# Node stages of a graph network rewritten as pipelines over batches, with residual products made where they are used and slab loads shared between SyncE and GpSimd

## The chip, the cores and the metric

The kernel runs on one core of a Trainium2 chip. The metric is the device time of one execution in microseconds (us); the median of the runs counts. TensorE is called PE here, VectorE DVE, ScalarE ACT, GpSimd Pool, SyncE SP.

## The reference

6250 nodes with 128 features and 100000 edges sorted by destination go through five graph layers: two attention layers, a max-message layer, an equivariant layer and a normalised layer. The part that matters here, cut down (the code is in NumPy style, `layernorm` without learned weights):

```
xl, xr = h @ Wl.T + bl, h @ Wr.T + br                     # attention layer, per node
e      = leaky_relu(xl[src] + xr[dst], 0.2) @ att         # per edge, and per node with itself
alpha  = exp(e - max over dst) / sum over dst
h_next = sum over dst(alpha * xl[src]) + h @ Wres.T + bias
# layer 1 takes relu(h_next of layer 0); after layer 2:
x1     = layernorm(x + h_next)
hidden = x1[src] @ W1[:128] + x1[dst] @ W1[128:256] + ew * W1[256] + b1   # max layer, per edge
m      = max over dst(relu(hidden) @ W2)
```

## The kernel before

The nodes are padded to 49 windows of 128, and seven windows make a batch. The edges are laid out in 832 tiles of 128, in 208 groups of four. `graph_layers` runs the stages one after the other, each in a block of its own, at whose end all engines meet: `prepare_schedule`, `prepare_tables`, then for each attention layer `attention_nodes` (an) and `attention_sweep` (as), then `max_nodes` (mn), `max_sweep` (ms), and six more stages that the change leaves as they are.

A sweep walks over the groups of edge tiles. Pool gathers the rows of the source nodes with 832 indirect DMAs (`gather_rows`, L499) into a ring of eight groups, so it may run 32 gathers ahead of PE. Before its groups, `attention_sweep` has a prologue over the batches: `right_b` makes the `xr` rows (L867) that DVE takes (L942) and SP stores, `both_b` (L875), the biased copy on ACT (L816), `own_leaky` (L949), `own_b` (L891) and `own_taken` (L969) make the score of each node with itself, and `skip_b` (L884), `skip_taken` (L957), an add of `x` (L963) and `skip_store` (L822) make the residual `res`, which goes to memory. The sweep leaves a slab (sum, denominator, running maximum) for each edge tile.

A node stage loads for each window the slab of its last tile. `load_last` (L517 to L522) reads seven tile numbers into SP's registers and issues seven DMAs. `self_coefficients` (L535 to L538) and `self_shares` (L543 to L546) join the slab with the node's own term. `attention_nodes(1)` then makes H with fourteen DVE operations for each batch (L610 with `res`, L614 with the slab), PE turns H (L683), ACT copies it into `hT` (L648, L649), PE multiplies it (L690), DVE adds the bias (L621, L622), ACT stores `xl` (L654). `turned` and `prod` have two buffers each in PSUM, and a helper sets PE's order:

```
def run_batches(stages):
    for step in range(NBATCH + max(lag for lag, _ in stages)):
        for lag, f in stages:
            if 0 <= step - lag < NBATCH:
                f(step - lag)
```

`max_nodes` handles one batch after the other: DVE's sums (L1179, L1183), `centre` (L1042 to L1047), a square root on ACT (L1200, while L1198 is an exponential, and both load ACT's table anew), `scale` (L1060 to L1064, L1055), PE's turn (L1070) and product with both halves of W1 (L1216), and DVE's fourteen copies and bias adds (L1166, L1167). SP stores x1, `ha` and `hb`.

## Time and profile before

| what | us |
|---|---|
| median of 3 runs (lowest, highest) | 6387.11 (6384.45, 6397.83) |
| profiled execution, its span | 6381.99, 6380.2 |
| `prepare_tables` | 78 to 185 |
| `attention_nodes(0)` | 185 to 214 |
| `attention_sweep(0)`: prologue, groups | 214 to 272, 272 to 1318 |
| `attention_nodes(1)` | 1322 to 1421 |
| `attention_sweep(1)`: prologue, groups | 1421 to 1488, 1488 to 2534 |
| `max_nodes` | 2537 to 2698 |
| `max_sweep` | 2698 to 3773 |
| the six stages after it | 3773 to 6380 |

The stage boundaries are read from the first and last instructions of each block, and all times count from the start of the span. Over the span PE is busy 72%, DVE 68%, Pool 64% and ACT 40%, but these are averages over stages with different limits, so what a change of one stage is worth has to be read from that stage.

### The profile page before, as it was taken

What the parts mean: (1) busy time and instruction counts of PE and PEld (TensorE: products, weight loads), DVE (VectorE), ACT (ScalarE), POOL (GpSimd) and SP (SyncE); (2) the same over time, 40 slices, a digit from 0 to 9 for tenths busy, and PEclk for the clock granted to TensorE, in tenths of its full rate; (3) what the DMA queues carried; (4) which work ended last, traced back from release to release, by engine and by line L of the source; (5) the groups of instructions that cost most, each with busy time, mean ns of one, the idle gap of its engine ahead of it and who ended that gap; (6) DMA issues with size and microseconds to landing.
All of it is one profiled execution on the core that took longest, in us unless ns stands there. A gap on an engine that the chain in (4) does not pass through costs nothing. (4 is left out here: it accounts for less than half of the span.)

```text
span 6380.2 us, 136110 instructions
## 1 busy us (share of the span) xinstructions
PE 4577.5 (72%) x27831; PEld 3700.9 (58%) x27831; DVE 4361.0 (68%) x15515; ACT 2578.7 (40%) x7165; POOL 4086.9 (64%) x4237
## 2 busy tenths in 40 slices
PE   1788888848888887389999865999999734444442
PEld 0677777747777776277777753766666533333332
DVE  5477777746777776688898874877777654444447
ACT  0266665614666665122222222888888510000000
POOL 1377777715777775077777741777777437777772
PEclk9899999969999999599999987999999855555555
DMA  4698888857888887499999963555555544555543
GB/s 123 169 217 209 209 209 209 209 140 199 211 209 210 209 210 179 126 255 260 262 263 261 260 174 87 150 153 153 153 155 154 144 120 105 106 106 106 106 106 79
DMA packets 1396365, 1110.76 MB, mean 174 GB/s; under 512 B 175829, under 2 KB 1220887, under 8 KB 1396005
## 3 DMA queue, kind: packets, MB, share of 16 engines
q1 hardware_dynamic: 823813, 532.94, 32.2%
q0 software_dynamic: 135360, 280.21, 20.0%
q10 hardware_dynamic: 437040, 296.02, 17.0%
q8 instruction: 42, 0.69, 0.0%
q14 instruction: 110, 0.90, 0.0%
HBM read 726.80 MB, written 390.99 MB: 175 GB/s over the span
## 5 line engine op out<-in xcount | busy, mean ns | idle before, releaser
L499 POOL DMA_INDIRECT as_rows<-xl,src x1664 | 1590.9, 956 | 743.2 <-issue 505.7
L499 POOL DMA_INDIRECT ms_rows<-ha,src x832 | 796.6, 957 | 440.1 <-issue 251.5
L499 POOL DMA_INDIRECT es_rows<-sv,src x832 | 814.5, 979 | 253.5 <-issue 252.0
L499 POOL DMA_INDIRECT ns_rows<-xd,src x832 | 787.2, 946 | 285.7 <-issue 253.2
L909 PE MATMUL as_banks<-ident,as_rows 128*128 128x128 f32 x3328 | 680.4, 287 | 314.8 <-DMA as_rows<-xl,src 290.2
L2074 PE MATMUL ns_total<-ns_rows,ns_pick 128*128 128x129 f32 x1664 | 430.1, 439 | 640.5 <-DMA ns_rows<-xd,src 637.9
L2074 PEld LDWEIGHTS ns_total<-ns_rows,ns_pick 128*128 128x128 f32 x1664 | 372.6, 329 | 697.9 <-DVE ns_pick L2086 455.6
L909 PEld LDWEIGHTS as_banks<-ident,as_rows 128*128 128x128 f32 x3328 | 512.2, 194 | 376.1 <-issue 355.4
L2086 DVE TENSOR_SCALAR ns_pick<-iota_f,dstrel 128x128 f32<-128x128 f32 x832 | 264.7, 319 | 570.9 <-PE ns_total L2074 570.8
L910 PE MATMUL as_banks<-as_hot_t,as_xr 128*128 128x128 f32 x3328 | 653.9, 279 | 0.0
L985 DVE SCALAR_TENSOR_TENSOR as_leaky<-as_banks,as_leaky 128x512 f32<-128x512 f32 x416 | 287.6, 691 | 483.5 <-ACT as_leaky L840 466.5
L1026 DVE SCALAR_TENSOR_TENSOR as_acc<-as_acc,as_rescale,as_banks 128x129 f32<-128x129 f32 x1664 | 578.9, 348 | 14.7 <-PE as_banks L930 10.5
L840 ACT ACTIVATE as_leaky<-as_banks 128x512 f32<-128x512 f32 x416 | 248.4, 597 | 810.9 <-PE as_banks L910 783.2
L930 PEld LDWEIGHTS as_banks<-as_rows,as_weight 128*128 128x128 f32 x3328 | 438.5, 192 | 209.8 <-issue 199.9
L1872 DVE SCALAR_TENSOR_TENSOR es_acc<-es_acc,same,es_total 128x256 f32<-128x256 f32 x832 | 393.9, 473 | 211.0 <-PE es_total L1816 210.1
L858 ACT ACTIVATE as_weight_t<-as_masked,as_minus_max 128x128 f32<-128x128 f32 x1664 | 527.6, 396 | 0.0
L910 PEld LDWEIGHTS as_banks<-as_hot_t,as_xr 128*128 128x128 f32 x3328 | 514.7, 195 | 0.0
L1076 ACT ACTIVATE nn_prod_inT<-nn_turned 128x512 f32<-128x512 f32 x7 | 4.2, 597 | 1113.1 <-PE nn_turned L1070 1113.1
L930 PE MATMUL as_banks<-as_rows,as_weight 128*128 128x129 f32 x3328 | 441.6, 275 | 10.9 <-DVE as_acc L1026 10.9
L916 PE MATMUL as_banks<-as_leaky,as_att_all 128*128 128x512 f32 x832 | 428.3, 597 | 0.0
L993 DVE CUSTOM_DVE_ANT_0 as_masked<-as_banks,as_masked 128x128 f32<-128x128 f32 x1664 | 385.0, 287 | 63.0 <-PE as_banks L916 57.1
L1320 ACT ACTIVATE ms_hidden<-ms_hidden_ps 128x512 f32<-128x512 f32 x208 | 124.2, 597 | 685.0 <-PE ms_hidden_ps L1348 559.0
(343 smaller groups left out, 10794.2 us busy)
## 6 DMA issues: line engine op xcount, KB each, us to landing
slab_att<-as_acc ACTq DMA_DIRECT2D x416, 260.0 KB
as_xr<-xr SPq DMA_DIRECT2D x1664, 64.0 KB
as_dst_row<-dst_rows SPq DMA_DIRECT2D x416, 256.0 KB
slab_equi<-es_acc SPq DMA_DIRECT2D x208, 512.0 KB
slab_max<-ms_acc ACTq DMA_DIRECT2D x208, 258.0 KB
slab_norm<-ns_acc SPq DMA_DIRECT2D x208, 258.0 KB, 3.4
ms_dst_row<-dst_rows ACTq DMA_DIRECT2D x208, 256.0 KB
ms_seg_row<-seg_rows ACTq DMA_DIRECT2D x208, 256.0 KB
```

Of the source, the lines that this page charges most:

```text
L499: pool.indirect_dma_start(out=rows[:, q, j, 0:width], out_offset=None, in_=table, in_offset=bass.IndirectOffsetOnAxis(ap=t.src[:, n:n + 1] ...
L858: last = act.activation(weight_t[:, q % 2, j, :], masked[:, q % 2, j, :], ACT.Exp, bias=minus_max[:, q % 4, j:j + 1])
L909: pe.matmul(out, rows[:, q, j, 0:D], t.ident[:, :], start=True, stop=False, skip_group_check=True)
L910: last = pe.matmul(out, xr[:, q % 4, j, :], hot_t[:, q % 4, j, :], start=False, stop=True, skip_group_check=True)
L916: pe.matmul(score[:, q % 2].rearrange("p j e -> p (j e)"), att_all[:, :], leaky[:, q % 2, :], start=True, stop=True).then_inc(s_score, 1)
L930: last = pe.matmul(total[:, j // 2, (j % 2) * C:(j % 2 + 1) * C], weight[:, q % 2, j, :], rows[:, q, j, :], start=True, stop=True)
L985: dve.scalar_tensor_tensor(out=leaky[:, q % 2, :], in0=z[:, q % 2, :], scalar=0.2, in1=leaky[:, q % 2, :], op0=ALU.mult, op1=ALU.add).then ...
L993: last = dve.tensor_tensor_reduce(masked[:, q % 2, j, :], score[:, q % 2, j, :], masked[:, q % 2, j, :], 1.0, -BIG, ALU.add, ALU.max, tile ...
L1026: dve.scalar_tensor_tensor(out=acc[:, q % 4, j, 0:C], in0=before, scalar=rescale[:, q % 4, j:j + 1], in1=total[:, j // 2, (j % 2) * C:(j % ...
L1872: dve.scalar_tensor_tensor(out=acc[:, q % 4, j, :], in0=before, scalar=t.same[:, bass.ds(g * GROUP + j, 1)], in1=total[:, j, :], op0=ALU.m ...
L2074: last = pe.matmul(total[:, q % 2, j // 2, (j % 2) * C:(j % 2 + 1) * C], pick[:, q % 2, j, :], rows[:, q, j, :], start=True, stop=True)
L2086: dve.tensor_scalar(pick[:, q % 2, j, :], t.iota_f[:, :], t.dstrel[:, bass.ds(g * GROUP + j, 1)], None, ALU.is_equal).then_inc(s_pick, 1)
```

## The change

It has five parts.

1. In `prepare_tables` the edge rows `dst_rows` and `seg_rows` are stored as bf16, and the sweeps load them so. One cast more (`rel_b`) and four bias operations stand on DVE.
2. `attention_nodes`, for both layers, gives up one of the two PSUM buffers of `turned` and `prod`; PE does the turn of a batch and then the products of that batch. For layer 1 PE makes the residual product (`skips`) into a double-buffered PSUM tile that L610's successor reads, ACT loads no `res`, and of the seven slabs of a batch SP loads four and Pool three.
3. `attention_sweep`'s prologue loses `skip_b`, `skip_taken`, the add of `x`, the loads of `x` and the store of `res`. `out_r` has four buffers.
4. `max_nodes` is a pipeline of batches on all engines. Own row, residual and `x` are summed by PE in PSUM (21 matmuls for a batch), DVE makes the moments with bn_stats, Pool makes the reciprocal root by Newton steps, ACT scales and normalises. Slab loads are shared between SP and Pool.
5. The product with the second half of W1 (`hb`) moves to a new prologue of `max_sweep`.

The core of the diff (the removed bodies of `skip_b`, `skip_taken` and of the old `max_nodes` are left out; the kernel above has them):

```diff
+    t.dst_rows = dram("dst_rows", [TABLE, P], BF16)
+    t.seg_rows = dram("seg_rows", [TABLE, P], BF16)
...
-    t.res = [dram(f"res{i}", [NPAD, D]) for i in range(2)]
...
+                    step(dve.tensor_tensor(t.att_bias[i][:, 0, :], t.att_bias[i][:, 0, :], t.att_bias[i][:, 2, :], ALU.add))
+                    step(dve.tensor_tensor(t.att_bias[i][:, 1, :], t.att_bias[i][:, 1, :], t.att_bias[i][:, 2, :], ALU.subtract))
...
+                step(dve.tensor_copy(rel_b[:, :, :], rel[:, :, :]))
...
+def load_last(nc, eng, engine, t, b, windows, slab, out, sem):
+    first = b * BATCH + windows.start
     _, tiles = nc.values_load_multi_w_load_instructions(
...
+        t.last_tile[0:1, first:first + windows.stop - windows.start], engines=[engine], min_val=0, max_val=TILES - 1)
+    for tile, w in zip(tiles, range(windows.start, windows.stop)):
+        eng.dma_start(out[:, w, :], slab[bass.ds(tile, 1)].rearrange("w p d -> p (w d)")).then_inc(sem, 16)
...
+        turned = ctx.enter_context(nc.psum_tensor(f"an{layer}_turned", [P, 2, 512], F32))
+        prod = ctx.enter_context(nc.psum_tensor(f"an{layer}_prod", [P, 2, 512], F32))
+        skip = ctx.enter_context(nc.psum_tensor(f"an{layer}_skip", [P, 2, 2, 512], F32))
...
+            @block.gpsimd
+            def _(pool):
+                if layer == 1:
+                    for b in range(NBATCH):
+                        load_last(nc, pool, mybir.EngineType.Pool, t, b, slice(4, BATCH), t.slab_att[0], acc[:, b], s_slab_rest[b])
...
+                    dve.wait_ge(s_skip, b + 1)
                     for w in range(BATCH):
                         last = dve.scalar_tensor_tensor(out=H[:, b % 2, w, :], in0=own_row[:, b, w, :], scalar=own[:, b % 2, 1, w:w + 1],
-                                                        in1=res[:, b, w, :], op0=ALU.mult, op1=ALU.add)
+                                                        in1=skip[:, b % 2, w // 4, (w % 4) * P:(w % 4 + 1) * P], op0=ALU.mult, op1=ALU.add)
...
-                        act.dma_start(res[:, b], node_batch(t.res[0], b)).then_inc(s_in[b], 16)
...
+                def skips(b):
+                    wait(pe, s_h, b - 1)
+                    for w in range(BATCH):
+                        last = pe.matmul(skip[:, b % 2, w // 4, (w % 4) * P:(w % 4 + 1) * P], t.hT[:, b * BATCH + w, :],
+                                         t.att_wt[0][:, 2, :], start=True, stop=True)
+                    last.then_inc(s_skip, 1)
...
-                    wait(pe, s_ht, b - 1)
+                    wait(pe, s_ht, b)
...
-                    wait(pe, s_xl, b - 1)
+                    wait(pe, s_xl, b)
...
-                run_batches([(0, turn), (1, products)])
+                if layer == 1:
+                    skips(0)
+                for b in range(NBATCH):
+                    if layer == 1 and b + 1 < NBATCH:
+                        skips(b + 1)
+                    turn(b)
+                    products(b)
...
+        out_r = sb("out_r", [P, 4, BATCH, D])
...
-                run_batches([(0, both_b), (0, skip_b), (1, own_b)])
+                run_batches([(0, both_b), (1, own_b)])
...
-                run_batches([(0, own_leaky_b), (0, skip_taken), (1, own_taken)])
+                run_batches([(0, own_leaky_b), (1, own_taken)])
...
+def layer_moments(dve, step, y, stats, moments, norm, s_moments):
+    var, root, half = (norm[:, i, :] for i in range(3))
+    for w in range(BATCH):
+        last = dve.bn_stats(stats[:, w, :], y[:, w, :])
+    step(last)
+    for w in range(BATCH):
+        last = dve.bn_aggr(moments[:, w, :], stats[:, w, :])
+    step(last)
+    step(dve.tensor_scalar(var, moments[:, :, 1], EPS, None, ALU.add))
+    step(dve.tensor_scalar(half.bitcast(I32), var.bitcast(I32), 1, None, ALU.logical_shift_right))
+    dve.tensor_scalar(root.bitcast(I32), half.bitcast(I32), -1.0, float(0x5f3759df), ALU.mult, ALU.add).then_inc(s_moments, 1)
+def newton_root(pool, step, norm, mean, s_norm):
+    var, root, half, tmp, shift = (norm[:, i, :] for i in range(5))
+    step(pool.tensor_scalar(half, var, -0.5, None, ALU.mult))
+    for _ in range(3):
+        step(pool.tensor_tensor(tmp, root, root, ALU.mult))
+        step(pool.tensor_tensor(tmp, tmp, half, ALU.mult))
+        step(pool.tensor_scalar(tmp, tmp, 1.5, None, ALU.add))
+        step(pool.tensor_tensor(root, root, tmp, ALU.mult))
+    step(pool.tensor_scalar(tmp, mean, -1.0, None, ALU.mult))
+    pool.tensor_tensor(shift, tmp, root, ALU.mult).then_inc(s_norm, 1)
...
+        acc = sb("acc", [P, 5, BATCH, D + 2])
...
+                def slabs(b):
+                    wait(pool, s_y, b - 4)
+                    load_last(nc, pool, mybir.EngineType.Pool, t, b, slice(4, BATCH), t.slab_att[1], acc[:, b % 5], s_slab_rest[b % 5])
+                def roots(b):
+                    p = b % 2
+                    pool.wait_ge(s_moments, b + 1)
+                    newton_root(pool, step, norm[:, p], moments[:, p, :, 0], s_norm)
+                run_batches([(4, roots), (0, slabs)])
...
+                def inputs(b):
+                    wait(sp, s_scaled, b - 2)
+                    wait(sp, s_base, b - 2)
+                    sp.dma_start(own_row[:, b % 3], node_batch(t.xl[1], b)).then_inc(s_in[b % 3], 16)
+                    sp.dma_start(x[:, b % 3], node_batch(t.x_pad, b)).then_inc(s_in[b % 3], 16)
...
+                def sums(b):
                     p = b % 2
...
+                    dve.wait_ge(s_base, b + 1)
+                    wait(dve, s_x1, b - 1)
                     for w in range(BATCH):
...
+                        last = dve.scalar_tensor_tensor(out=y[:, p, w, :], in0=acc[:, b % 5, w, 0:D], scalar=own[:, b % 3, 0, w:w + 1],
+                                                        in1=base[:, p, w // 4, (w % 4) * P:(w % 4 + 1) * P], op0=ALU.mult, op1=ALU.add)
+                    last.then_inc(s_y, 1)
+                    dve.wait_ge(s_y, b + 1)
+                    layer_moments(dve, step, y[:, p], stats[:, p], moments[:, p], norm[:, p], s_moments)
+                run_batches([(1, shares), (0, parts), (2, sums)])
...
+                run_batches([(1, scale), (0, exps), (3, copies), (2, normalised), (4, taken)])
...
+                def bases(b):
+                    p = b % 2
+                    pe.wait_ge(s_scaled, b + 1)
+                    wait(pe, s_y, b - 1)
+                    for w in range(BATCH):
+                        out = base[:, p, w // 4, (w % 4) * P:(w % 4 + 1) * P]
+                        pe.matmul(out, t.hT[:, b * BATCH + w, :], t.att_wt[1][:, 2, :], start=True, stop=False, skip_group_check=True)
+                        pe.matmul(out, t.ident[:, :], x[:, b % 3, w, :], start=False, stop=False, skip_group_check=True)
+                        last = pe.matmul(out, t.ident[:, :], scaled[:, b % 2, w, :], start=False, stop=True, skip_group_check=True)
+                    last.then_inc(s_base, 1)
+                run_batches([(4, products), (3, turn), (1, bases)])
...
+                for b in range(NBATCH):
+                    sp.wait_ge(s_base_taken, b + 1)
+                    sp.dma_start(node_batch(t.hb, b), out_b[:, b % 4]).then_inc(s_base_out[b % 4], 16)
+                for p in range(4):
+                    sp.wait_ge(s_base_out[p], 16 * ((NBATCH + 3 - p) // 4))
...
+                for b in range(NBATCH):
+                    wait(pe, s_base_taken, b - 3)
+                    for w in range(BATCH):
+                        last = pe.matmul(banks[:, 2 * (b % 4) + w // 4, (w % 4) * P:(w % 4 + 1) * P], t.hT[:, b * BATCH + w, :], W1b[:, :],
+                                         start=True, stop=True)
+                    last.then_inc(s_base, 1)
+                pe.wait_ge(s_base_taken, NBATCH)
...
+                for b in range(NBATCH):
+                    dve.wait_ge(s_base, b + 1)
+                    wait(dve, s_base_out[b % 4], 16 * (b // 4))
+                    k = 2 * (b % 4)
+                    dve.tensor_tensor(out_b[:, b % 4, 0:4, :], banks[:, k, :].rearrange("p (w n) -> p w n", n=P), bcast_mid(t.b1_row[:, :], 4), ALU.add)
+                    dve.tensor_tensor(out_b[:, b % 4, 4:7, :], banks[:, k + 1, 0:3 * P].rearrange("p (w n) -> p w n", n=P),
+                                      bcast_mid(t.b1_row[:, :], 3), ALU.add).then_inc(s_base_taken, 1)```

On PE in `attention_nodes(0)` (an_turned and an_prod are the PSUM tiles of the turn and of the product) the rows stood before like this, from the first turn on:

```order
L683 MATMUL an_turned<-ident,an_H 128x128 x14
L690 MATMUL an_prod<-att_wt,hT 128x128 x7
L683 MATMUL an_turned<-ident,an_H 128x128 x7
L690 MATMUL an_prod<-att_wt,hT 128x128 x7
L683 MATMUL an_turned<-ident,an_H 128x128 x7
```

And now, at the same place:

```order
L705 MATMUL an_turned<-ident,an_H 128x128 x7
L712 MATMUL an_prod<-att_wt,hT 128x128 x7
L705 MATMUL an_turned<-ident,an_H 128x128 x7
L712 MATMUL an_prod<-att_wt,hT 128x128 x7
L705 MATMUL an_turned<-ident,an_H 128x128 x7
```

Two turns stood ahead of the first product, so that a turn always lay between the turn of a batch and its product; now the product follows its own turn.

On PE in `attention_nodes(1)`, where an_skip is the new residual product, the order now is this (before, it was that of `attention_nodes(0)`):

```order
L692 MATMUL an_skip<-att_wt,hT 128x128 x14
L705 MATMUL an_turned<-ident,an_H 128x128 x7
L712 MATMUL an_prod<-att_wt,hT 128x128 x7
L692 MATMUL an_skip<-att_wt,hT 128x128 x7
L705 MATMUL an_turned<-ident,an_H 128x128 x7
L712 MATMUL an_prod<-att_wt,hT 128x128 x7
```

The residual of the next batch stands ahead of the turn of this one.

On DVE in `max_nodes`, one batch before (mn_y is the sum that is normalised, mn_stats its moments, mn_O the product on its way out):

```order
L1179 SCALAR_TENSOR_TENSOR mn_y<-mn_own_row,mn_own,mn_res 128x128 x7
L1183 SCALAR_TENSOR_TENSOR mn_y<-mn_acc,mn_own,mn_y 128x128 x7
L1042 TENSOR_REDUCE mn_stats<-mn_y 128x7
L1043 TENSOR_SCALAR mn_stats<-mn_stats 128x7
L1044 TENSOR_TENSOR mn_y<-mn_y,mn_stats 128x896
L1045 TENSOR_TENSOR mn_square<-mn_y 128x896
L1046 TENSOR_REDUCE mn_stats<-mn_square 128x7
L1047 TENSOR_SCALAR mn_stats<-mn_stats 128x7
L1166 COPY mn_O<-mn_prod 128x128
L1167 TENSOR_TENSOR mn_O<-mn_prod,mn_bias 128x128
```

And one batch now, from the shares of one batch to the shares of the next:

```order
L541 TENSOR_TENSOR mn_part<-mn_acc,ceiling 128x7
L542 TENSOR_TENSOR mn_rest<-mn_part,self_score 128x7
L543 TENSOR_TENSOR mn_part<-mn_part,mn_rest 128x7
L544 TENSOR_TENSOR mn_part<-self_score,mn_rest 128x7
L1212 SCALAR_TENSOR_TENSOR mn_y<-mn_acc,mn_own,mn_base 128x128 x7
L1056 BN_STATS mn_stats<-mn_y 128x6 x7
L1059 BN_AGGR mn_moments<-mn_stats 128x2 x7
L1061 TENSOR_SCALAR mn_norm<-mn_moments 128x7
L1062 TENSOR_SCALAR mn_norm<-mn_norm 128x7
L1063 TENSOR_SCALAR mn_norm<-mn_norm 128x7
L549 TENSOR_TENSOR mn_rest<-mn_acc,mn_own 128x7
L550 TENSOR_TENSOR mn_rest<-mn_rest,mn_own 128x7
```

The pair L1166 and L1167 stood seven times for a batch; these fourteen, one of the two sums and the wide operations of the moments have left DVE.

## Rows read from the trace of the kernel before

**Rows 1.** Busy us and (count) of each engine by stretch, then PEclk, DMA share, GB/s.

```profile
185.20:214.10 28.90, 17.91 (x147) 17.50 (x147) 8.09 (x14) 8.13 (x15) 0.00 (x0) 0.80 0.79 224
214.10:271.30 57.20, 50.09 (x322) 42.10 (x322) 24.49 (x47) 8.10 (x14) 31.51 (x32) 0.91 0.63 183
1330.00:1431.00 101.00, 39.89 (x208) 37.94 (x209) 47.15 (x174) 8.12 (x21) 6.81 (x8) 0.60 0.51 131
2540.00:2697.00 157.00, 57.71 (x147) 39.58 (x147) 104.34 (x336) 26.51 (x41) 0.00 (x0) 0.57 0.44 124
```

**Rows 2.** Groups by line on Pool: busy us, mean ns, idle before and releasers.

```profile
L499 POOL DMA_INDIRECT as_rows<-xl,src x1664 | 1590.9, 956 | 743.2 <-issue 505.7 <-POOLq L552 162.7 <-PE as_banks L930 74.8
L499 POOL DMA_INDIRECT ns_rows<-xd,src x832 | 787.2, 946 | 285.7 <-issue 253.2 <-ACTq L2053 32.5
...
L250 POOL IOTA ps_tile_i<- 128x7 int32 x1 | 0.1, 135 | 0.0
```

**Rows 3.** Timeline, prologue of `attention_sweep(1)`: start, us, engine, line, operation, [idle <-releaser].

```profile
1443.02 1.09 DVE L963 TENSOR_TENSOR as_out_s<-as_out_s,as_x_in 128x896 f32<-128x896 f32 x1
...
1443.27 1.66 POOL L499 DMA_INDIRECT as_rows<-xl,src  x1 [0.30 <-issue]
```

**Rows 4.** Timeline of `attention_nodes(0)`.

```profile
194.91 0.93 PE L683 MATMUL an_turned<-ident,an_H 128*128 128x128 f32 x7
...
195.67 1.73 PE L690 MATMUL an_prod<-att_wt,hT 128*128 128x128 f32 x14
...
195.87 0.60 ACT L648 ACTIVATE hT<-an_turned 128x512 f32<-128x512 f32 x1 [1.35 <-PE an_turned L683]
...
197.23 0.93 PE L683 MATMUL an_turned<-ident,an_H 128*128 128x128 f32 x7
```

**Rows 5.** PE's timeline, prologue of `attention_sweep(0)`.

```profile
247.06 1.77 PE L875 MATMUL as_banks<-hT,att_wsum 128*128 128x512 f32 x4 [0.26 <-DVE self_score L969]
...
264.37 1.77 PE L875 MATMUL as_banks<-hT,att_wsum 128*128 128x512 f32 x4 [0.26 <-DVE self_score L969]
```

**Rows 6.** DVE in the cycle that begins at 247.06.

```profile
250.06 1.09 DVE L949 SCALAR_TENSOR_TENSOR as_own_leaky<-as_biased 128x896 f32<-128x896 f32 x1 [3.05 <-ACT as_biased L816]
```

**Rows 7.** PE's timeline, prologue of `attention_sweep(1)`.

```profile
1455.43 2.72 PE L875 MATMUL as_banks<-hT,att_wsum 128*128 128x512 f32 x4 [1.06 <-DVE self_score L969]
...
1477.49 3.35 PE L875 MATMUL as_banks<-hT,att_wsum 128*128 128x512 f32 x4 [1.69 <-DVE self_score L969]
```

**Rows 8.** Timeline of `attention_nodes(1)`.

```profile
1344.60 0.32 ACT L643 ACTIVATE an_own<-an_part 128x14 f32<-128x14 f32 x2 [33.08 <-issue]
...
1347.66 1.93 DVE L614 SCALAR_TENSOR_TENSOR an_H<-an_acc,an_own,an_H 128x128 f32<-128x128 f32 x7
...
1359.74 0.69 DVE L621 TENSOR_TENSOR an_xl<-an_prod,att_bias 128x512 f32<-128x512 f32 x1 [4.83 <-PE an_prod L690]
...
1366.28 1.76 PE L683 MATMUL an_turned<-ident,an_H 128*128 128x128 f32 x7 [6.58 <-DVE an_H L614]
...
1367.83 3.14 PE L690 MATMUL an_prod<-att_wt,hT 128*128 128x128 f32 x14
...
1407.47 1.93 DVE L614 SCALAR_TENSOR_TENSOR an_H<-an_acc,an_own,an_H 128x128 f32<-128x128 f32 x7
```

**Rows 9.** Timeline of `max_nodes`, and the first DMA of `max_sweep`.

```profile
2550.14 0.17 DVE L535 TENSOR_TENSOR mn_part<-mn_acc,ceiling 128x7 f32<-128x7 f32 x1 [17.07 <-DMA mn_own_row<-xl]
...
2563.29 0.16 DVE L535 TENSOR_TENSOR mn_part<-mn_acc,ceiling 128x7 f32<-128x7 f32 x1
...
2583.36 0.16 DVE L535 TENSOR_TENSOR mn_part<-mn_acc,ceiling 128x7 f32<-128x7 f32 x1
...
2697.97 0.32 SPq L1285 DMA_DIRECT2D ms_W1c<-in_L_gnn_W_dram  x1
```

**Rows 10.** Groups by line on DVE in `max_nodes`.

```profile
L1166 DVE COPY mn_O<-mn_prod 128x128 f32<-128x128 f32 x49 | 14.0, 286 | 11.5 <-PE mn_prod L1216 10.7
```

**Rows 11.** DVE's first one-hot of `max_sweep`.

```profile
2714.78 0.53 DVE L1378 TENSOR_SCALAR ms_hot_t<-ms_dst_row,iota_p 128x512 f32<-128x512 f32 x1 [11.44 <-DMA ms_hb<-hb]
```

More of the change, by code:

```diff
@@ L577, in attention_nodes @@
         s_own = sem("s_own")
+        s_skip = sem("s_skip")
         s_h = sem("s_h")
@@ L878, in both_b @@
                     last.then_inc(s_both, 1)
-                def skip_b(b):
-                    wait(pe, s_skip_taken, b - 1)
-                    pe.wait_ge(s_right_taken, NBATCH)
-                    for w in range(BATCH):
-                        last = pe.matmul(banks[:, 2 * (b % 2) + w // 4, (w % 4) * P:(w % 4 + 1) * P], t.hT[:, b * BATCH + w, :],
-                                         t.att_wt[layer][:, 2, :], start=True, stop=True)
-                    last.then_inc(s_skip, 1)
                 def own_b(b):
@@ L1117, in max_nodes, with _ @@
-        s_out = [sem(f"s_out{p}") for p in range(2)]
-        s_xout = [sem(f"s_xout{p}") for p in range(2)]
+        s_ha = sem("s_ha")
+        s_out = [sem(f"s_out{p}") for p in range(3)]
+        s_xout = [sem(f"s_xout{p}") for p in range(4)]
         with nc.Block() as block:
+            @block.gpsimd
+            def _(pool):
+                step = Chain(pool, s_pool)
+                def slabs(b):
[6 more added lines that the diff above has]
+                run_batches([(4, roots), (0, slabs)])
@@ L1141, in _ @@
[L1141 to L1153 removed]
+                    slabs(b)
@@ new lines, in _ @@
+                    inputs(b)
+                slabs(3)
+                for b in range(3, NBATCH):
+                    inputs(b)
+                    if b + 1 < NBATCH:
+                        slabs(b + 1)
+                    out(b - 3)
+                for b in range(NBATCH - 3, NBATCH):
+                    out(b)
+                sp.dma_start(t.b1_row[:, :], row(b1)).then_inc(s_b1, 16)
+                for p in range(4):
+                    sp.wait_ge(s_xout[p], 16 * ((NBATCH + 3 - p) // 4))
@@ L1155, in _ @@
+                for p in range(3):
+                    sp.wait_ge(s_out[p], 16 * ((NBATCH + 2 - p) // 3))
+                sp.wait_ge(s_b1, 16)
             @block.vector
@@ L1157, in _, with parts, shares @@
                 step = Chain(dve, s_dve)
-                dve.wait_ge(s_w, 32)
-                def products(b):
+                def parts(b):
+                    dve.wait_ge(s_slab[b % 5], 16 * 4 * (b // 5 + 1))
+                    dve.wait_ge(s_slab_rest[b % 5], 16 * (BATCH - 4) * (b // 5 + 1))
+                    wait(dve, s_own, b - 1)
+                    self_coefficients(dve, step, t, 1, b, acc[:, b % 5], part[:, b % 2], rest[:, b % 2], s_part)
+                def shares(b):
+                    dve.wait_ge(s_own, b + 1)
+                    self_shares(dve, step, acc[:, b % 5], own[:, b % 3], rest[:, b % 2])
+                    dve.engine_nop().then_inc(s_share, 1)
@@ L1194, in _, with scale @@
+                run_batches([(1, shares), (0, parts), (2, sums)])
             @block.scalar
             def _(act):
-                for b in range(NBATCH):
+                def scale(b):
+                    act.wait_ge(s_share, b + 1)
+                    act.wait_ge(s_in[b % 3], 32 * (b // 3 + 1))
+                    wait(act, s_base, b - 1)
+                    for w in range(BATCH):
+                        last = act.activation(scaled[:, b % 2, w, :], own_row[:, b % 3, w, :], ACT.Copy, scale=own[:, b % 3, 1, w:w + 1])
+                    last.then_inc(s_scaled, 1)
@@ L1201, in _, with copies, normalised @@
+                def copies(b):
                     act.wait_ge(s_turn, b + 1)
-                    wait(act, s_prod, b * BATCH)
-                    copy_batch(act, yT, turned).then_inc(s_yt, 1)
+                    copy_batch(act, t.hT[:, b * BATCH:(b + 1) * BATCH, :], turned).then_inc(s_xt, 1)
+                def normalised(b):
+                    p = b % 2
+                    act.wait_ge(s_norm, b + 1)
+                    wait(act, s_turn, b - 3)
+                    wait(act, s_xout[b % 4], 16 * (b // 4))
+                    for w in range(BATCH):
+                        last = act.activation(x1[:, b % 4, w, :], y[:, p, w, :], ACT.Identity, scale=norm[:, p, 1, w:w + 1], bias=norm[:, p, 4, w:w + 1])
+                    last.then_inc(s_x1, 1)
@@ L1208, in _ @@
[L1208 to L1217 removed]
+                pe.wait_ge(s_w, 16)
@@ new lines, in turn, with products @@
+                def turn(b):
+                    pe.wait_ge(s_x1, b + 1)
+                    wait(pe, s_xt, b)
+                    turn_batch(pe, t, turned, x1[:, b % 4]).then_inc(s_turn, 1)
+                def products(b):
+                    pe.wait_ge(s_xt, b + 1)
+                    wait(pe, s_ha, b)
+                    for w in range(BATCH):
+                        last = pe.matmul(prod[:, w // 4, (w % 4) * P:(w % 4 + 1) * P], t.hT[:, b * BATCH + w, :], W[:, :], start=True, stop=True)
+                    last.then_inc(s_prod, 1)
```

253 lines of the change are left out of this document (91 added, 162 removed).

## The prediction

> **What bounds the kernel now.** I read the busy table by stretches first, then Pool's groups by line, then the timelines of the five places that the change touches, and the waits in them.
>
> Pool sets the pace of the attention sweeps. Its 1664 gathers there are busy for 1590.9 us and have 505.7 us of their own issue between them, together 1.26 us for a gather, or 1048 us for the 832 of a sweep [rows 2]. All that Pool waits for PE in both sweeps is 74.8 us [rows 2]: the ring of 32 gathers is full before the prologue lets PE take the first group. So nothing that only makes PE, DVE, ACT or the DMA queues lighter among the groups moves the end. What can move it are the node stages, where Pool stands still, and the two prologues, as long as the time they lose is not more than that stall.
>
> In the node stages no engine is full. PE is busy 62%, 40% and 37% of `attention_nodes(0)`, `attention_nodes(1)` and `max_nodes`, and its granted clock there is 0.80, 0.60 and 0.57, against 0.91 where it is busy 88% [rows 1]. So a mean matmul in the later two runs near the lower level, 1.2 GHz. These stages are chains from batch to batch, and each term below is a new batch pitch worked out along the longest chain.
>
> **Tables, +1.** The wide cast `rel_b` is bounded by nothing and by a two-input operation of the same width, 1.09 [rows 3]; four 128x128 operations at 0.28 [rows 10] are 1.1 more, or nothing where DVE waits for transfers anyway. I take +1 (0 to +2).
>
> **`attention_nodes(0)`, +11.** Before, batches followed each other at 197.23 − 194.91 = 2.32 us, with the turn of one batch beside ACT's copies of another [rows 4]. Now PE waits for the copies of its own turn: turn to ACT's start 0.96, two copies of 0.60 and about 0.45, then the product's 1.73 [rows 4], together 3.7. Six pitches of 1.4 more are +8. At the lower level turn and product take 1.76 and 3.14 [rows 8], so the pitch is about 6.0, and the term +22. PE's share would be 2.66 of 3.7, or 72%, and at 62% it had 0.80 [rows 1]: I take 4.2, so +11 (+8 to +22).
>
> **Prologue of `attention_sweep(0)`, −6.** Before, a cycle is (264.37 − 247.06)/3 = 5.8 us [rows 5]: `both_b`, `skip_b` and `own_b` stand one behind the other on PE. With `skip_b` gone PE has `both_b`'s 1.77 and the short `own_b`, and another chain ends last: from `both_b`'s start over ACT's copy to the end of `own_leaky`, 250.06 + 1.09 − 247.06 = 4.1 [rows 5, 6], then `own_taken`, 0.16 as other 128x7 operations [rows 9], and 0.26 to PE [rows 5]: 4.5. Where `both_b` runs at the lower level (2.72 [rows 7]) it is 5.5. I take 5.0: seven cycles of 0.8 less, −6 (−9 to 0).
>
> **Prologue of `attention_sweep(1)`, −13.** Its cycle is (1477.49 − 1455.43)/3 = 7.35 [rows 7], as DVE has the wide add of 1.09 [rows 3] besides. The chain that stays is the same, 4.5 to 5.5, but PE had less of the high clock here: I take 5.5, seven times 1.85, −13 (−20 to −6). Both prologues lose 19 together, far less than the stall of 74.8 that they set [rows 2], so all of it reaches the end.
>
> **`attention_nodes(1)`, −20.** The pitch is (1407.47 − 1347.66)/6 = 9.97 [rows 8]. DVE waits up to 4.83 in each batch for a product that stands behind the next turn on PE [rows 8]. In the new order it doesn't. DVE's own work is two sums of 1.93, eight small operations of 0.17 and 1.2 for the bias [rows 8]: 6.5, with hops 7.2. PE needs one turn, two products (one is the residual) and the copies between: 0.93 + 2 × 1.73 + 1.2 = 5.6 at the high level [rows 4], so DVE leads; at the lower one 1.76 + 6.28 + 1.9 = 9.9 [rows 8], so nothing is won. PE's share would be some 65 to 80%: I take 8.2, six times 1.8, −11. The start: ACT's first exponential came at 1344.60, behind 14 DMA issues on ACT's queue that had begun with the stage [rows 8]; seven are gone, worth at most 11; what is late next is the second batch's slabs, which stand ahead of the first sum on DVE. I take −8 (0 to −11), and −1 at the end. Together −20 (−29 to −4). SP issues four slab loads for a batch instead of seven. A direct load on Pool has no row; below is nothing, and I take a gather's 1.26 [rows 2], with which three loads fit twice into the pitch.
>
> **`max_nodes`, −37.** Before, the pitch is 2583.36 − 2563.29 = 20.07, and the stage takes 2697.97 − 2537.4 = 160.6 [rows 9]. The new chain spans two batches. From ACT's last copy of `taken`: PE has a product 1.73, a turn 0.93 and 21 matmuls for the base 5.2 [rows 4], together 7.9, or 14.3 at the lower level [rows 8]; DVE has seven sums 1.93 [rows 8], seven bn_stats and seven bn_aggr, bounded by 0.16 [rows 9] and 0.286 [rows 10] for each (I take 0.28 and 0.17), and three small ones of 0.17: 5.7; Pool has 15 small operations in a chain, bounded below by 0.135 [rows 2] and above by twice its 0.30 of issue (I take 0.3: 4.5); ACT has seven operations of about 0.3 (half of 0.60 for a quarter of the columns [rows 4]), 2.2, and two copies 1.1; hops are 1. That is 22.4 for two batches, 11.2 for one, or 14.4 at the lower level. At 70 to 75% PE's share is above that of the stretch with 0.80 [rows 1], which makes 12.3. DVE's 7.6 for a batch and DMA (2.3 MB a batch, about 10 us at the 224 GB/s of one such stretch [rows 1]) lie below. To the first normalised batch: DVE's first operation at 2550.14 came 12.8 after the start, with a wait for all loads [rows 9]; now slabs on two queues come sooner, but scale 2.2, base 5.2 to 9.4, sums 5.7, roots 4.5 and ACT's 2.2 follow, 37 from the start. Then six pitches, 74, and turn, copies, product, copies, store and block end, 12. Together 123, −37 (−52 with a pitch of 10, −18 with 14.4 and a late start).
>
> At this place a rule of the Trainium skill speaks against the change. The row first: a gather that began at 1443.27 inside DVE's two-input add took 1.66 instead of 0.94 [rows 3]. The Trainium skill, "SBUF — State Buffer", section "Who interferes with whom", says that a DVE instruction with two inputs in SBUF contends with a GpSimd instruction that reads SBUF, and that the loser waits for the whole instruction. By that rule Pool's root operations would lose to DVE's eight small two-input operations, at most 1.4 in each batch, so the sum would be some 4 higher; the wide sums now have one input in PSUM and would not count.
>
> **`max_sweep`, 0.** Before, the first one-hot came at 2714.78, 16.8 after the stage's start [rows 9, 11]. The new `hb` prologue puts seven products (1.73 to 3.14 each) and stores ahead, some 18 to 22. The cover is the ring: 32 gathers of 1.26 last 40 us [rows 2], and 16.8 + 20 is 37. Without that cover it is +6 at worst.
>
> **Gathers, 0.** With half the bytes in `dst_rows` the attention gathers could fall from 956 to the 946 ns of the normalised sweep [rows 2]: 2496 of them, −25 at most. The slow gather above shows DVE as the cause, not bytes, so I take nothing.
>
> **Sum.** +1 + 11 − 6 − 13 − 20 − 37 = −64. Against the profiled execution's 6382 that is 6318. The median of the runs is 5 above that execution, so I predict 6323. A change under 0.2% (13 us) could not be told from none with runs that scatter as these do.
>
> **Rivals.**
> *PE stays at the lower level in all the touched stages*: the clocks of 0.60 and 0.57 speak for it, the 0.80 to 0.91 at higher shares against it [rows 1]. +1 + 22 + 0 − 6 − 4 − 18 = −5, so 6382, no change.
> *The pipeline of `max_nodes` doesn't run as one*: the wait of PE's product for the copies of the batch before, and four engines in one loop, keep the pitch near 17 to 20. Then its term is 0 to −10, and the time 6350 to 6360. Against it stands that no step of the loop is as long as the work taken off DVE.
> *All the favourable ends*: +1 + 8 − 9 − 20 − 29 − 52 = −101, so 6286, and 6261 if the gathers gain too.
> *Slower: direct loads on Pool are dear.* With a price p each, three loads and their register reads (about 1.5) set the pitch of `attention_nodes(1)` at 3p + 1.5, and that of `max_nodes`, where loads for batch b + 4 stand behind the roots of batch b, at half of 14.8 + 3p. Against −64, the gain is gone at p = 5.0; at 6 the time is 6415. For it: Pool's spans in this trace are never a direct load. Against: the slowest gather near is 1.66 [rows 3]. The Trainium skill, "DMA: Bandwidth & Descriptors", section "Anatomy of one DMA — SWDGE (gpsimd) path", gives about 2.0 us of fixed cost for such a DMA; with that as the price of an issue the sum would stay at −64.
>
> **Chances.** My case, 6280 to 6350: 0.64. Favourable ends with the gathers, below 6280: 0.10. `max_nodes` not pipelined, 6350 to 6374: 0.14. Lower clock throughout, within 13 of before: 0.07. Dear loads: 0.05. Faster is the first three, 0.88; same 0.07; slower 0.05. The range 6275 to 6360 leaves out about two in ten.
>
> **What would show it.** PE rows of `attention_nodes(0)` with a pitch near 4; `both_b` every 5 to 5.5; H in `attention_nodes(1)` every 8.2; normalised batches of `max_nodes` in pairs, two every 24 to 25; Pool's wait for PE down from 74.8 to some 56; the first one-hot of `max_sweep` 35 to 38 after its start and Pool without a wait there. I am wrong if Pool's direct loads take over 3 us each, if the clock in these stages doesn't rise, or if Pool stands still at the start of `max_sweep`.

## The result, and the profile after

The changed kernel takes 6286.65 us (median of 4 runs, 6285.34 to 6292.49) against 6390.43 for the kernel before, measured beside it: ratio 0.9839, interval 0.9822 to 0.9856. A second time, beside some of the experiments, it took 6275.98 against 6383.95 (0.9833, 0.9819 to 0.9846). It is faster by 104 to 108 us, where 64 had been forecast; the time lies in the range.

The profiled execution took 6292.49, the slowest of its four, with a span of 6290.8, which is 89.4 less than before. The other 14 of the 104 lie between these two executions and the medians: the profiled one of the kernel before was 8 under its median, that of the changed kernel 6 over. This is where the 89 come from (a stage begins with its first instruction, a DMA issue included, and all of these are differences of such starts):

| stage | before | after | difference | forecast |
|---|---|---|---|---|
| start and `prepare_tables` | 185.2 | 184.9 | −0.3 | +1 |
| `attention_nodes(0)` | 28.9 | 40.7 | +11.8 | +11 |
| `attention_sweep(0)` | 1108.0 | 1098.6 | −9.4 | −6 |
| `attention_nodes(1)` | 99.3 | 66.6 | −32.7 | −20 |
| `attention_sweep(1)` | 1115.9 | 1100.9 | −15.1 | −13 |
| `max_nodes` | 160.6 | 114.1 | −46.5 | −37 |
| `max_sweep` and the rest | 3682.2 | 3684.9 | +2.7 | 0 |

The stretches of the touched stages in the changed kernel, with the same columns as [rows 1] (`attention_nodes(0)`, the first prologue, `attention_nodes(1)`, `max_nodes`):

```profile
184.90:225.60 40.70, 23.11 (x147) 20.92 (x147) 8.09 (x14) 8.13 (x15) 0.00 (x0) 0.75 0.55 159
225.60:275.70 50.10, 45.19 (x225) 36.71 (x225) 17.68 (x34) 8.12 (x14) 32.24 (x32) 0.74 0.51 138
1324.30:1390.80 66.50, 35.73 (x245) 32.69 (x245) 42.95 (x168) 7.79 (x21) 11.29 (x21) 0.78 0.55 147
2491.70:2605.80 114.10, 64.59 (x441) 62.66 (x441) 40.58 (x224) 48.09 (x133) 34.33 (x126) 0.74 0.52 143
```

The third line of [rows 1] begins 8 us after `attention_nodes(1)` and runs 10 us into the next prologue. Over the stage itself PE was busy 31% before, not 40%, at a granted clock of 0.57, not 0.60:

```profile
1322.10:1421.40 99.30, 30.90 (x147) 29.11 (x147) 43.69 (x168) 8.12 (x21) 0.00 (x0) 0.57 0.51 130
```

PEclk is the share of its full clock that PE was granted; the lower of its two levels, 1.2 GHz, would be 0.5. It rose from 0.57 to 0.78 and 0.74 in the two stages where PE got more to do, and fell from 0.91 to 0.74 in the prologue that lost its residual product. The Pool groups after, answering to [rows 2], with the new loads and a root operation:

```profile
L504 POOL DMA_INDIRECT as_rows<-xl,src x1664 | 1587.4, 954 | 652.4 <-issue 505.4 <-POOLq L558 92.8 <-PE as_banks L930 54.3
...
L528 POOL DMA_DIRECT2D an_acc<-slab_att x21 | 11.3, 537 | 38.2 <-issue 37.5
...
L1072 POOL TENSOR_TENSOR mn_norm<-mn_norm 128x7 f32<-128x7 f32 x21 | 4.2, 201 | 1.6
```

Pool's wait for PE is 54.3 instead of 74.8, as forecast (some 56), and a direct load costs Pool 0.54 us, with about 1.5 for the register reads of three, so the rival of dear loads is out.

In `attention_nodes(0)`, PE's rows of one batch after, against [rows 4]:

```profile
207.64 1.83 PE L712 MATMUL an_prod<-att_wt,hT 128*128 128x128 f32 x14 [1.07 <-ACT hT L665]
209.31 0.93 PE L705 MATMUL an_turned<-ident,an_H 128*128 128x128 f32 x7
211.30 1.83 PE L712 MATMUL an_prod<-att_wt,hT 128*128 128x128 f32 x14 [1.07 <-ACT hT L665]
```

PE stands for 1.07 us in each batch until ACT has copied its turn, and a batch takes 3.66 instead of 2.32; the first two ran at the lower level and took 5.9 to 6.0 each.

The first prologue after, on PE, against [rows 5]:

```profile
225.68 13.01 PE L875 MATMUL as_banks<-att_wt,hT 128*128 128x128 f32 x98 [5.23 <-PEq L558]
...
244.54 1.77 PE L883 MATMUL as_banks<-hT,att_wsum 128*128 128x512 f32 x4 [0.26 <-DVE self_score L954]
...
265.38 3.35 PE L883 MATMUL as_banks<-hT,att_wsum 128*128 128x512 f32 x4 [0.26 <-DVE self_score L954]
```

The `both_b` rows are (265.38 − 244.54)/4 = 5.2 apart (before 5.8). But all seven `right_b` batches now run through in 13.0 us; before, `both_b` began 16.6 after the first of them.

DVE in `attention_nodes(1)` after, against [rows 8]:

```profile
1341.31 1.93 DVE L630 SCALAR_TENSOR_TENSOR an_H<-an_acc,an_own,an_H 128x128 f32<-128x128 f32 x7
...
1355.76 0.69 DVE L637 TENSOR_TENSOR an_xl<-an_prod,att_bias 128x512 f32<-128x512 f32 x1
...
1378.67 1.93 DVE L630 SCALAR_TENSOR_TENSOR an_H<-an_acc,an_own,an_H 128x128 f32<-128x128 f32 x7
```

H comes every (1378.67 − 1341.31)/6 = 6.23 us instead of 9.97, and the bias add no longer waits. ACT's normalisations in `max_nodes`, and after them DVE's moments of one batch, against [rows 9, 10]:

```profile
2520.88 2.80 ACT L1245 ACTIVATE mn_x<-mn_y,mn_norm 128x128 f32<-128x128 f32 x7 [11.04 <-POOL mn_norm L1076]
...
2541.95 2.80 ACT L1245 ACTIVATE mn_x<-mn_y,mn_norm 128x128 f32<-128x128 f32 x7 [5.83 <-POOL mn_norm L1076]
...
2551.47 2.79 ACT L1245 ACTIVATE mn_x<-mn_y,mn_norm 128x128 f32<-128x128 f32 x7
...
2564.49 2.80 ACT L1245 ACTIVATE mn_x<-mn_y,mn_norm 128x128 f32<-128x128 f32 x7 [5.64 <-POOL mn_norm L1076]
...
2587.66 2.80 ACT L1245 ACTIVATE mn_x<-mn_y,mn_norm 128x128 f32<-128x128 f32 x7 [5.81 <-POOL mn_norm L1076]
```

```profile
2557.30 1.45 DVE L1056 BATCH_NORM_STATS2 mn_stats<-mn_y 128x6 f32<-128x128 f32 x7
2558.79 0.58 DVE L1059 BATCH_NORM_AGGREGATE mn_moments<-mn_stats 128x2 f32<-128x6 f32 x7
```

The normalisations come in pairs, two batches in 2564.49 − 2541.95 = 22.5 us, and ACT waits some 5.7 for Pool's roots in each pair. The start of `max_sweep`, answering to [rows 9, 11]:

```profile
2605.86 0.36 SPq L1358 DMA_DIRECT2D ms_W1b<-in_L_gnn_W_dram  x1
...
2637.61 0.49 DVE L1472 TENSOR_SCALAR ms_hot_t<-ms_dst_row,iota_p 128x512 f32<-128x512 bf16 x1 [10.36 <-DMA ms_hb<-hb]
```

The first one-hot comes 31.8 after the start instead of 16.8, inside the 40 us of the ring, and Pool does not wait.

### The profile page after: what moved, and what is told of

Read it like the earlier page. It is cut to its first block and busy times, and to the rows that moved or that the text cites. A ratio compares the mean times of both kernels' runs of the same rounds, so it can differ in the third digit from the quotient of the medians.

```text
span 6290.8 us, 136761 instructions
## 1 busy us (share of the span) xinstructions
PE 4594.9 (73%) x28125; PEld 3725.1 (59%) x28125; DVE 4286.6 (68%) x15387; ACT 2602.2 (41%) x7258; POOL 4131.8 (66%) x4384
## 5 line engine op out<-in xcount | busy, mean ns | idle before, releaser
L504 POOL DMA_INDIRECT as_rows<-xl,src x1664 | 1587.4, 954 | 652.4 <-issue 505.4
L504 POOL DMA_INDIRECT es_rows<-sv,src x832 | 816.4, 981 | 253.5 <-issue 252.3
L504 POOL DMA_INDIRECT ms_rows<-ha,src x832 | 796.4, 957 | 272.3 <-issue 251.5
L504 POOL DMA_INDIRECT ns_rows<-xd,src x832 | 787.6, 947 | 284.0 <-issue 253.2
L930 PEld LDWEIGHTS as_banks<-as_rows,as_weight 128*128 128x128 f32 x3328 | 438.0, 192 | 209.3 <-issue 199.7
L930 PE MATMUL as_banks<-as_rows,as_weight 128*128 128x129 f32 x3328 | 441.6, 275 | 10.9 <-DVE as_acc L1011 10.9
L1399 ACT ACTIVATE ms_hidden<-ms_banks 128x512 f32<-128x512 f32 x208 | 124.2, 597 | 667.8 <-PE ms_banks L1435 585.9
```

Of the source, the lines that this page charges most:

```text
L504: pool.indirect_dma_start(out=rows[:, q, j, 0:width], out_offset=None, in_=table, in_offset=bass.IndirectOffsetOnAxis(ap=t.src[:, n:n + 1] ...
L930: last = pe.matmul(total[:, j // 2, (j % 2) * C:(j % 2 + 1) * C], weight[:, q % 2, j, :], rows[:, q, j, :], start=True, stop=True)
```

## The experiments

Kernels that were measured together share a chip and the runs of the kernel before. From one such group to another the same kernel differs by up to 11 us, so times are compared within a group, and stages by their starts.

**The buffers of `attention_nodes(0)`.** Two buffers and the old order for layer 0 of the changed kernel:

```diff
+        n = 2 if layer == 0 else 1
-        turned = ctx.enter_context(nc.psum_tensor(f"an{layer}_turned", [P, 2, 512], F32))
+        turned = ctx.enter_context(nc.psum_tensor(f"an{layer}_turned", [P, n, 2, 512], F32))
...
-                    wait(pe, s_ht, b)
+                    wait(pe, s_ht, b - n + 1)
...
+                if layer == 0:
+                    run_batches([(0, turn), (1, products)])
```

> The changed kernel with two PSUM buffers and the old order of PE given back to attention_nodes(0) alone. If the lost overlap of turn and copies is the whole cost there, that stage goes from 40.8 us back to 29 and the time falls by 11 to 12, to about 6275. Rival: the longer stage was bound by something else (its loads, the clock at its start), and then it stays at 38 to 41 and the time at 6285 to 6290.

6260.92 us, ratio 0.9809 (0.9796 to 0.9823). The stage:

```profile
184.30:213.30 29.00, 18.86 (x147) 18.44 (x148) 8.09 (x14) 8.13 (x15) 0.00 (x0) 0.79 0.79 223
```

The stage takes 29.0 us, as before the change: the lost overlap is the whole cost there, shown. With the changed kernel's order the stage takes 38.0 to 40.7 in the five profiles that have it, so the cost is 9 to 12. The edit gives back the buffers and the order together. The wait of 1.07 belongs to the order: the next run keeps both buffers in its stage, and its product behind its own turn waits as long for ACT's copy. By the ratios to the kernel before (0.9833 and 0.9839 for the changed kernel) the time is 15 to 19 us below the changed kernel's, more than the stage gives; whether the rest is scatter stays open.

**The order in `attention_nodes(1)` alone**, in the kernel before:

```diff
-                run_batches([(0, turn), (1, products)])
+                if layer == 0:
+                    run_batches([(0, turn), (1, products)])
+                else:
+                    for b in range(NBATCH):
+                        turn(b)
+                        products(b)
```

> The kernel before with one edit: in attention_nodes(1) PE does turn and products of a batch in that order, so that no product stands behind the next turn. Residual still loaded, two buffers still there. Theory order: H every 6.3 to 7.2 us instead of 9.97, the stage 16 to 22 shorter, the time 6368 to 6374. Rival, loads and clock: what made the stage faster in the changed kernel is that PE is busier with the residual products (higher clock) and that seven loads are gone; then the pitch here stays at 9 to 10 and the time within 5 of the kernel before.

6361.19 us against 6387.92, ratio 0.9955 (0.9941 to 0.9969). DVE, PE's product of one batch, ACT's first exponential, and the stage:

```profile
1348.29 1.93 DVE L614 SCALAR_TENSOR_TENSOR an_H<-an_acc,an_own,an_H 128x128 f32<-128x128 f32 x7
...
1358.12 1.83 PE L690 MATMUL an_prod<-att_wt,hT 128*128 128x128 f32 x14 [1.07 <-ACT hT L649]
...
1385.74 1.93 DVE L614 SCALAR_TENSOR_TENSOR an_H<-an_acc,an_own,an_H 128x128 f32<-128x128 f32 x7
```

```profile
1345.23 0.32 ACT L643 ACTIVATE an_own<-an_part 128x14 f32<-128x14 f32 x2 [33.91 <-issue]
```

```profile
1320.80:1398.00 77.20, 28.66 (x148) 25.20 (x149) 43.31 (x168) 7.79 (x21) 0.00 (x0) 0.63 0.66 168
```

H comes every 6.24 us, at a granted clock of 0.63. The order is the whole gain in pitch, with PE still near its lower level, and the rival (loads and clock) falls. The stage takes 76.9, 22 less than before; the changed kernel's takes 66.6. The 10 between them are the start: the second sum of the first batch begins 27.5 after the stage's start here and 17.0 in the changed kernel. ACT here still issues 14 loads ahead of its first exponential, and SP alone loads the slabs, which by the run with all slab loads on SP below is 3.5 of the 10.

**The bf16 rows alone**, in the kernel before:

```diff
-    t.dst_rows = dram("dst_rows", [TABLE, P])
+    t.dst_rows = dram("dst_rows", [TABLE, P], BF16)
```

(and the same for `seg_rows`, their casts and the tiles they are loaded into.)

> The kernel before with the edge rows stored and loaded as bf16, nothing else. Theory, Pool sets the pace: the bytes fall, the gathers do not get faster, the time is the same within 5. Rival, gathers compete with the loads for the DMA queues: gathers fall from 956 towards 946 ns and the time by up to 25.

6377.22 us, ratio 0.9987 (0.9978 to 0.9996). Pool's gathers:

```profile
L502 POOL DMA_INDIRECT as_rows<-xl,src x1664 | 1589.2, 955 | 745.9 <-issue 503.7 <-POOLq L555 162.7 <-PE as_banks L933 79.5
```

The DMA rate in the sweep fell from 209 to 183 GB/s, the gathers stayed at 955 ns, and both attention sweeps took what they took before (1108.3 and 1116.4). So the rival falls. But the median is 10.7 lower, where the theory had at most 5, and no stage of the profile accounts for it (its span is 4.9 lower). Scatter between executions would do it, but that is not shown; it stays open whether some of it is real.

**All slab loads on SP**, in the changed kernel:

```diff
-                        load_last(nc, pool, mybir.EngineType.Pool, t, b, slice(4, BATCH), t.slab_att[0], acc[:, b], s_slab_rest[b])
...
-                        load_last(nc, sp, mybir.EngineType.SP, t, b, slice(0, 4), t.slab_att[0], acc[:, b], s_slab[b])
+                        load_last(nc, sp, mybir.EngineType.SP, t, b, slice(0, BATCH), t.slab_att[0], acc[:, b], s_slab[b])
```

(and likewise in `max_nodes`.)

> The changed kernel with all seven slab loads of a batch on SP again in both node stages, Pool only making the roots. Theory, the split only helps the start: after the first two batches loads are ahead, attention_nodes(1) 3 to 8 longer and max_nodes 3 to 8 longer, the time 6293 to 6303. Rival, the split carries the pipelines: SP's seven loads and register reads, 6.4 to 9 us for a batch, exceed the pitch of 6.2, and attention_nodes(1) goes back by 15 or more, the time above 6305.

6289.17 us, ratio 0.9845 (0.9831 to 0.9858). `attention_nodes(1)` takes 71.9 and `max_nodes` 119.1, each 5 longer. In the later batches of the first, DVE waits about half a microsecond for slabs, and these batches are 7.0 apart.

```profile
1361.70 0.17 DVE L541 TENSOR_TENSOR an_part<-an_acc,ceiling 128x7 f32<-128x7 f32 x1 [0.57 <-DMA an_acc<-slab_att]
...
1368.74 0.17 DVE L541 TENSOR_TENSOR an_part<-an_acc,ceiling 128x7 f32<-128x7 f32 x1 [0.58 <-DMA an_acc<-slab_att]
```

So the split is worth 5 in each stage, as the theory had it, and far from the rival's 15. Most of it is the start, as the theory said. In `attention_nodes(1)` the first batch's second sum begins 20.5 after the stage's start instead of 17.0, and the pitch of H grows from 6.23 to 6.55. In `max_nodes` the first normalisation begins 34.7 after the start instead of 29.2, and the pitch stays at 11.0. The median does not tell these 10 us (0.9845 against 0.9833 and 0.9839, with overlapping intervals); they stand in the stages alone.

**Normalising one step later**, in the changed kernel's `max_nodes`:

```diff
-                run_batches([(1, scale), (0, exps), (3, copies), (2, normalised), (4, taken)])
+                run_batches([(1, scale), (0, exps), (4, copies), (3, normalised), (5, taken)])
...
-                run_batches([(4, products), (3, turn), (1, bases)])
+                run_batches([(5, products), (4, turn), (1, bases)])
```

> The changed kernel with ACT's normalisation of a batch one step later in max_nodes (and turn, copies, product and taken with it); no other edit. Theory loop: two batches take 22.5 us because ACT waits for Pool's roots of a batch before it may scale the own row of the next but one; with the step between, the pitch falls from 11.2 to 8 to 10, the stage from 114 to 101 to 108, the time 6 to 13 below the changed kernel's in the same call. Rival, capacity: the loads (2.3 MB a batch) or PE at the lower clock set the pitch; then it stays at 11 or more, the longer pipeline costs one step more, and the time is 3 to 10 above the changed kernel's.

6262.36 us against 6275.98 for the changed kernel, measured beside it: 13.6 less. ACT's waits in the stage:

```profile
ACT mn_x L1245 <- POOL mn_norm L1076: 2.7, 3, 1.5
```

In the first profile of the changed kernel the same wait is:

```profile
ACT mn_x L1245 <- POOL mn_norm L1076: 30.5, 5, 11.0
```

The normalisations are 8.4 apart ((2558.86 − 2508.55)/6) and the stage takes 96.2 instead of the 111.9 of the changed kernel measured beside it. The chain over two batches was the bound, not loads and not PE's clock.

**Both edits together**, the two buffers and the later normalisation:

> The changed kernel with two PSUM buffers and the old order in attention_nodes(0) (11.8 us in the stage) and ACT's normalisation one step later in max_nodes. If both add up, the time is 18 to 25 below the changed kernel's in this call, near 6250 to 6265. Rival: the second edit gives nothing, and the time is that of the first alone, 11 to 14 below.

6250.58 us, 25.4 below the changed kernel measured beside it; ratio to the kernel before 0.9798 (0.9784 to 0.9811). The two stages are some 11 and 17 shorter than in that kernel, so the edits add up. This beats both kernels.

**Two buffers of `out_r`**, in the changed kernel:

```diff
-        out_r = sb("out_r", [P, 4, BATCH, D])
+        out_r = sb("out_r", [P, 2, BATCH, D])
```

> The changed kernel with two buffers of out_r instead of four in the prologues of the attention sweeps. Theory, removing the residual is what shortened the prologues: without the extra buffers they stay within 2 us of 50, and the time within 4. Rival, the buffers carry half of it: DVE waits again for the stores of xr, the first group comes 3 to 6 us later in each sweep, and the time is 6 to 12 above the changed kernel's in this call.

6285.69 us, 9.7 above the changed kernel measured beside it. DVE's wait for the stores of `xr` in the first prologue is back:

```profile
DVE as_out_r L942 <- DMA xr<-as_out_r: 7.5, 5, 2.7
```

With four buffers it is 1.1. To the first group the prologues take 55.8 and 57.0 us here, 50.0 and 53.4 with four buffers, and 57.8 and 66.5 in the kernel before. So the buffers give 5.8 and 3.6, and the removal of the residual with its add of `x` the rest, 2.0 and 9.5. The 3.6 is rough, as the second prologue took 50.0 to 54.3 in the eight profiles with four buffers. The rival's numbers came out in both prologues and in the time; only in the second prologue is the larger part the removal, as the theory had it.

**The changed kernel again**, beside the last three:

> The changed kernel as it is, on the same chip as the three beside it, since runs of one kernel on different chips scatter by more than the edits are worth: 6280 to 6295.

6275.98 us, a little below what was expected. Its span of 6276.5 is 103.7 below that of before; `attention_nodes(0)` took 38.7 and the attention gathers 950 ns.

**The one-hot with its sum**, in the kernel of both edits; the output is the same:

```diff
-                    dve.tensor_scalar(hot_t[:, q % 4].rearrange("p j e -> p (j e)"), dst_row[:, q % 4, :], t.iota_p[:, :], None,
-                                      ALU.is_equal).then_inc(s_hot, 1)
+                    dve.tensor_scalar(hot_t[:, q % 4].rearrange("p j e -> p (j e)"), dst_row[:, q % 4, :], t.iota_p[:, :], 0.0,
+                                      ALU.is_equal, ALU.add, accum_out=hot_sum[:, q % 4:q % 4 + 1]).then_inc(s_hot, 1)
```

> The kernel of both edits (two buffers in attention_nodes(0), normalisation one step later) with one edit more: in the attention sweeps DVE's one-hot operation also writes out its sum, which nothing uses. In the traces so far all gathers that took over 0.97 us between 550 and 950 us, 24 of 326 in the kernel before, overlap that operation. Theory: the operation in its present form holds the gathers up; with the sum it takes longer on DVE (0.5 to about 0.7 us) but the gathers fall from 950 to 945 ns, and the time by 5 to 10 against the same kernel without it. Rival: gathers are held up by any operation there or by what stands beside it, so their mean stays at 949 to 951 and the time within 3.

> The kernel of both edits as it is, on the same chip as the one beside it: 6245 to 6260.

6256.97 us with the sum and 6260.32 without (ratios 0.9791 and 0.9797, their intervals overlap): no difference in time can be told, and the theory's 5 to 10 is not shown. What it showed of the gathers is in the last section.

## Why the prediction came out as it did

The time lies in the range and faster was right, but the gain was put 40 too small. Of these 40, 25 stand in the stages of the profile and 14 lie between the profiled executions and the medians: I put the median 5 over the profiled execution, and that of the changed kernel came out 6 under. The time is that of the rival with all the favourable ends (6286), but not by its terms: `attention_nodes(1)` went past its end of −29, `attention_nodes(0)` took +11.8 where the rival had +8, and the prologues and `max_nodes` stayed short of theirs.

*Tables, `attention_nodes(0)`:* the tables came out at −0.3 where +1 was forecast, less than profiles differ. The second stage came out as forecast, and the first experiment shows the cause.

*Prologues, −6 and −13:* the sizes were near (−7.8 and −13.1 to the first group), the reason was not complete. I priced only the shorter cycle. The step that failed is that `out_r`'s two more buffers were given no term; they are worth 5.8 and about 3.6. In the first prologue the size came out by luck: what the missing residual gives there is 2.0 and not 6, and the buffers give the rest.

*`attention_nodes(1)`, −20 against −32.7:* the step that was mis-sized is the pitch, 8.2 against 6.23. I blended DVE's 7.2 with 9.9 for PE at the lower level. Both ends were off: DVE's work takes 6.2 to 6.4 with its hops, and PE's clock rose to 0.78, so that before the last batch DVE waited for PE only once, 0.86 us for the first product. The mechanism (the product behind the next turn) was right: the order alone gives 6.24. The start, −8, came out at −8.5: the first batch's second sum began 1347.66 − 1322.13 = 25.5 after the stage's start [rows 8], now 17.0.

*`max_nodes`, −37 against −46.5:* the chain was the one described, and the later normalisation shows it. Two terms were mis-sized. The pitch was 11.1 instead of 12.3, as bn_stats and bn_aggr take 0.21 and 0.08 each where I had 0.28 and 0.17, and the base ran mostly at the high level (4.9 to 5.6 us in five batches of seven). The first normalised batch was done 32 after the start instead of 37. The end, 15.4 instead of 12, went the other way. No run takes the parts of the new stage (PE's sum, Pool's roots) from each other.

*The clock:* I took it from PE's busy share, by which a busier stage gets a higher clock. The lines after do not bear that out: PE was granted 0.74 in the first prologue, where it was busy 90%, and 0.78 in `attention_nodes(1)`, where it was busy 54%.

*What the prediction took from the Trainium skill:* by the rule of the Trainium skill, "SBUF — State Buffer", section "Who interferes with whom", the roots would lose up to 1.4 in a batch to DVE's small operations. They did run beside them: of the 70 `tensor_tensor` operations of the roots, 18 overlap one of DVE's `tensor_tensor`. But these took 0.206 us on average and those with nothing of DVE beside them 0.201. The longest is this one:

```profile
2549.10 0.17 DVE L552 TENSOR_TENSOR mn_own<-mn_own,mn_rest 128x14 f32<-128x14 f32 x1
...
2549.10 0.24 POOL L1074 TENSOR_TENSOR mn_norm<-mn_norm 128x7 f32<-128x7 f32 x1
```

So the trace shows a loss of 0.04 at most, and the 4 us are not there. The Trainium skill, "DMA: Bandwidth & Descriptors", section "Anatomy of one DMA — SWDGE (gpsimd) path", gives a fixed cost of about 2.0 us for such a DMA, most of it the wait until the write is confirmed. No run here shows when Pool's direct loads landed; what a load takes of Pool's time is 0.54, and that was what mattered.

*`max_sweep`, 0:* the ring hid the new prologue, as said. The prologue put the first one-hot 15 us later, a little less than the 18 to 22 that I had. The +2.7 for it and the six stages after is no more than they differ between profiles.

*Gathers, 0:* the bytes do nothing to them, as forecast. But they do change from run to run, between 949 and 958 ns in the eleven profiles without the one-hot's sum, for the reason below.

## What to carry to other kernels

In a pipeline of batches read who waits for whom across steps: here a product behind the next turn cost 22 us, and an ACT queue that waited for Pool's roots one step too early 14, while no engine was full. The same order of turn and product gained those 22 us where DVE leads and cost 9 to 12 in the shortest stage, where PE leads and now waits for the copy, so decide it for each stage. In `attention_nodes(1)` the second PSUM buffer did nothing for the pitch (6.24 with two, 6.23 with one); what it alone is worth in `attention_nodes(0)` no run shows. Store buffers of a prologue that looks bound by its engines may be worth more than the work taken out of it, as in the first prologue (5.8 against 2.0).

## What the runs showed of the hardware

DVE's one-hot holds Pool's gathers up. In the kernel before, 24 of the 318 gathers that began between 550 and 950 us took over 0.97 us (the expectation's 326 counts some twice), and the one-hot ran beside each of them, as here:

```profile
715.68 1.07 POOL L499 DMA_INDIRECT as_rows<-xl,src  x1 [0.30 <-issue]
...
716.14 0.48 DVE L1018 TENSOR_SCALAR as_hot_t<-as_dst_row,iota_p 128x512 f32<-128x512 f32 x1
```

That is not chance: the 82 gathers with a one-hot beside them took 986 ns on average, the other 236 took 944. In the form that also writes out its sum the one-hot takes 0.74 instead of 0.51 us, no gather of 319 is over 0.97, those beside a one-hot take 944 ns as the others do, and the mean of both sweeps falls to 946:

```profile
L504 POOL DMA_INDIRECT as_rows<-xl,src x1664 | 1574.3, 946 | 640.0 <-issue 499.7 <-POOLq L558 79.7 <-PE as_banks L934 60.6
```

The kernel without it, on the same chip, had 956. The two sweeps were 12 us shorter in the profiles, of which the spans kept 7; the medians cannot tell it. What the gathers show agrees with the Trainium skill, "SBUF — State Buffer", section "Who interferes with whom": a `tensor_scalar` may take both of DVE's ports and then shuts GpSimd out, but not in the form that writes out its accumulator.

PE's granted clock rose from 0.57 to 0.74 in `max_nodes`, where 441 matmuls in 114 us took the place of 147 in 157, and fell from 0.91 to 0.74 in the first prologue, where 225 in 50 us took the place of 322 in 57. PE's busy share there was 88% and then 90%, as a matmul takes longer at the lower level (1.77 and 3.35 us for the same four in the first prologue). That the number of matmuls is the cause was not tested by itself.
